# Running sixteen expert blocks inside the last two attention batches of an adaLN block with gated linear attention and a top-2 mixture of experts

## What was changed

The last turns of the pipeline are replaced by a list per engine (`drain`) that names each remaining piece with its batch and puts expert blocks between them. Sixteen blocks (EB = 16) are run in this way, out of rows of batches 0 to 5. They are full blocks only: their own table (`early_table`) counts the whole blocks that each expert has after six batches, and needs no padding. A second table (`late_table`) places the remaining 23 blocks behind those taken. TensorE's list has block 0 behind `p3_rank:6`; blocks 0 to 5 stand between the pieces of batch 7, and 6 to 15 behind them. GpSimd scatters batch 6 ahead of block 0's output, and batch 7 between the outputs of blocks 5 and 6.

For this the buffers of the blocks (`XR`, `Ids`, `W1b`, `XThi`, `XTlo`, `G`, `YS`) no longer lie over those of attention; `UT` and `At` share the space of `Ln1` and `Stmp` instead, with a wait each, and `Stage` is halved. In PSUM the transposed rows and the output of W2 have one buffer each instead of two (`psX`, `psY`), in the two banks of the scores. ScalarE changes its function table between exp and gelu four times among the first blocks. SyncE writes the padding behind the load of block 15.

```diff
+EARLY = B - 2
+EB = 16
+LATE = NBLK - EB
...
+        XR = [sb(f"XR{r}", [P, BH, RW]) for r in range(RING)]
+        Ids = [sb(f"Ids{r}", [P, BH, 2], U32) for r in range(RING)]
+        W1b = [sb(f"W1b{u}", [P, 2, HID], F32R) for u in range(2)]
+        XThi = [sb(f"XThi{u}", [P, BT], F32R) for u in range(2)]
+        XTlo = [sb(f"XTlo{u}", [P, BT], F32R) for u in range(2)]
+        G = [sb(f"G{u}", [P, KH, BT]) for u in range(2)]
+        YS = [sb(f"YS{r}", [P, BH, D]) for r in range(RING)]
...
-        Stage = sa("Stage", [P, 2, HID])
+        Stage = sa("Stage", [P, 1, HID])
...
+        UT = Ln1[0:LR, :]
...
-        At = sa("At", [P, C, D])
+        At = Stmp[:].rearrange("p a v -> p (a v)").rearrange("p (c d) -> p c d", c=C)
...
-        psX, psH, psY = (psA[0], psA[7]), (psA[1:3], psA[3:5]), psA[5:7]
+        psX, psY = psS1[:, 0:BT], psS0[:, 0:BT]
+        psH = ((pjA, pjB), (psK, psD))
...
+            for word in drain.split():
+                if ":" in word:
+                    name, b = word.split(":")
+                    piece[name](int(b), int(b) % 2)
+                else:
+                    blocks(word)
...
+            def early(word):
+                if word == "fill":
+                    a(0, 0, 0)
+                    a(1, 1, 0)
+                    b(0, 0, 0)
+                    return
+                first, _, end = word.partition("-")
+                for j in range(int(first), int(end or first) + 1):
+                    step(j, j % RING, j // RING, 2)
...
+            for u in range(2):
+                sp.wait_ge(s[f"scat{u}"], 16 * TOP * C * EARLY // 2)
+            sp.wait_ge(s["tab_row"], 1)
+            for j in range(EB):
+                next_load(j, j % RING)
+
             sp.wait_ge(s["pad_at"], 1)
             for e in range(E):
                 at = sp.value_load(PadAt[0:1, e:e + 1], min_val=e * REG, max_val=e * REG + N)
                 sp.dma_start(rows_dram[bass.ds(at, BT), :].rearrange("(j p) d -> p j d", p=P), pad).then_inc(s["pads"], 16)
 
...
-                load(first_row(j), r)
-
-            with sp.Fori(0, NBLK // RING - 1) as i:
+            sp.wait_ge(s["tab_row"], 2)
+            with sp.Fori(0, LATE // RING) as i:
                 for r in range(RING):
-                    next_load(i * RING + (RING + r), r)
-            for j in range(NBLK // RING * RING, NBLK):
...
+                     "p2_project:7 p3_scatter:6 p3_rows:7 0-5 p3_scatter:7 6-15", early,
...
+                nc.scalar.copy(OT[:, j, :], ((psT, psO) if last(b) else (psS0, psS1))[j][:]).then_inc(s["oT"], 1)
...
+                     "p2_keysT:7 p2_rows:7 p2_weights:7 p2_output01:7 p3_norm:6 p2_output23:7 p2_squares:7 p3_logits:6 "
+                     "p2_gbrow:7 p2_rms:7 p3_rank:6 gelu fill 0 p2_transpose0:7 p2_transpose1:7 1 2 exp p3_norm:7 gelu 3 "
+                     "p3_logits:7 4 5 exp p3_rank:7 gelu 6-15", early,
...
                 wait(dve, "rows_used", b)
+                wait(dve, "x2", b)
...
+                if isinstance(b, int) and b == EARLY - 1:
+                    wait(dve, "cnt_e", 1)
+                    v.tensor_copy(NbE[:, 0, :], psT[:, CNT:CNT + E]).then_inc(s["cnt_sb"], 1)
...
+            def early_table():
+
+                dve.wait_ge(s["w_lo"], E)
+                f, ends = NbE[:, 1, :], NbE[:, 2, :]
+                link(v.tensor_copy(NbI[:, 0, :], NbE[:, 0, :]))
+                link(v.tensor_scalar(NbI[:, 1, :], NbI[:, 0, :], BT.bit_length() - 1, None, ALU.logical_shift_right))
+                link(v.tensor_copy(f, NbI[:, 1, :]))
+                link(v.tensor_tensor_scan(ends, Ones[:, 0:E], f, 0.0, ALU.mult, ALU.add))
+                over = lambda a: a.rearrange("p (o e) -> p o e", o=1).to_broadcast([P, EB, E])
+                jn = Jn[:, 0:EB].rearrange("p (j o) -> p j o", o=1).to_broadcast([P, EB, E])
...
+                v.tensor_copy(Tab[:, 1, 0:EB], BlE[:, 0, :]).then_inc(s["tab_e"], 1)
+                link(v.tensor_tensor(LeE[:, 1, :, :], LeE[:, 0, :, :], over(f), ALU.mult))
...
+                v.scalar_tensor_tensor(Tab[:, 0, 0:EB], BlE[:, 2, :], float(BT), BlE[:, 3, :], ALU.mult, ALU.add).then_inc(s["tab_row"], 1)
...
+            def late_table():
+
+                took, before, ahead = NbE[:, 3, :], NbE[:, 4, :], NbE[:, 5, :]
+                link(v.tensor_scalar(took, NbE[:, 2, :], float(EB), None, ALU.min))
+                link(v.tensor_tensor(before, NbE[:, 2, :], NbE[:, 1, :], ALU.subtract))
+                link(v.tensor_scalar(before, before, float(EB), None, ALU.min))
+                link(v.tensor_tensor(took, took, before, ALU.subtract))
+                dve.wait_ge(s["cnt_ps"], 1)
...
+                link(v.tensor_tensor(Le[:, 0, :, :], over(Nb[:, 3, :]), jn, ALU.is_le))
+                link(v.tensor_reduce(Bl[:, 0, :], Le[:, 0, :, :], axis=AX.X, op=ALU.add))
+                v.tensor_scalar(Tab[:, 1, EB:], Bl[:, 0, :], float(E - 1), None, ALU.min).then_inc(s["tab_e"], 1)
+                link(v.tensor_tensor(Le[:, 1, :, :], Le[:, 0, :, :], over(ahead), ALU.mult))
...
+                v.tensor_scalar(Tab[:, 0, EB:], Bl[:, 1, :], float(SPARE), None, ALU.min).then_inc(s["tab_row"], 1)
...
+                     "p2_mask0:7 p2_mask1:7 p2_state:7 p3_stats:6 p2_rows:7 p2_rowgates:7 p3_norm:6 p2_mask2:7 p3_places:6 "
+                     "p2_mask3:7 table p3_rows:6 p2_squares:7 p3_logits:6 p3_rank:6 p3_counts:6 fill p2_rms:7 p3_softmax:6 "
+                     "p3_slots:6 0 1 p2_project:7 p3_stats:7 2 p3_norm:7 3 p3_places:7 p3_rows:7 4 p3_logits:7 p3_rank:7 "
+                     "p3_counts:7 5 p3_softmax:7 p3_slots:7 table2 6-15", early,
...
+                if last(b):
+                    wait(pe, "slot", b)
                 wait(pe, "pt", C * b + C)
-                for j, ps in enumerate((psS0, psS1)):
+                for j, ps in enumerate((psT, psO) if last(b) else (psS0, psS1)):
...
+                if isinstance(b, int) and b in (EARLY - 1, B - 1):
+                    mm(psT[:, CNT:CNT + E], Ones[:], Count[:, C, :], start=True, stop=True).then_inc(s["cnt_e" if b < B - 1 else "cnt_ps"], 1)
...
-            pe.wait_ge(s["slot"], B)
-            mm(psT[:, 0:E], Ones[:], Count[:, C, :], start=True, stop=True).then_inc(s["cnt_ps"], 1)
-
-            pe.wait_ge(s["tab_e"], 1)
-            pe.wait_ge(s["w_lo"], E)
-            pe.wait_ge(s["w2_in"], 16)
-            pe.wait_ge(s["at_g"], B)
...
-                wait(pe, "xt_lo", j - 1)
+                wait(pe, "xt_lo", j)
                 for half in range(BH):
-                    ins = nc.tensor.transpose(psX[r % 2][:, half * P:(half + 1) * P], XR[r][:, half, 0:D], Id[:])
+                    ins = nc.tensor.transpose(psX[:, half * P:(half + 1) * P], XR[r][:, half, 0:D], Id[:])
...
-                wait(pe, f"ys{r % 2}", turn * (BH * RING // 2) + r // 2 * BH)
+                wait(pe, f"ys{(r + 1) % 2}", turn * (BH * RING // 2) + (r + 1) // 2 * BH)
...
+                if word == "fill":
+                    pe.wait_ge(s["tab_e"], 1)
+                    pe.wait_ge(s["w_lo"], E)
+                    pe.wait_ge(s["w2_in"], 16)
+                    pe.wait_ge(s["pt"], C * B)
+                    pe.wait_ge(s["vg"], C * B)
+                    pe.wait_ge(s["s_st"], 3 * B)
+                early_blocks(word)
...
+                     "p2_chunk1:7 p2_score2:7 p2_score3:7 p2_chunk2:7 p2_chunk3:7 p3_transpose:6 p3_logits:6 p3_rank:6 "
+                     "fill 0 p2_transpose:7 1 p2_project:7 2 3 p3_transpose:7 4 p3_logits:7 5 p3_rank:7 6-15", early,
...
+            pe.wait_ge(s["tab_e"], 2)
+            run_blocks(pe, step)
```

More of the change, by code:

```diff
@@ L39 @@
 NBLK = (TOP * N + E * (BT - 1)) // BT
-TURNS = (NBLK - 2) // RING
+EARLY = B - 2
+EB = 16
+LATE = NBLK - EB
+assert EB % RING == 0 and EB * BT <= TOP * T * EARLY - E * (BT - 1) + BT - 1
+TURNS = (LATE - 2) // RING
 POOL_OUT = (1, 5)
@@ L151, in build_program @@
         NbI = sa("NbI", [P, 2, E], I32)
-        Le = Stage[:].rearrange("p a n -> p (a n)")[:, 0:2 * NBLK * E].rearrange("p (a j e) -> p a j e", a=2, e=E)
-        Bl = sa("Bl", [P, 4, NBLK])
-        a_ctx.close()
[L156 to L162, removed]
+        Le = Stage[:].rearrange("p a n -> p (a n)")[:, 0:2 * LATE * E].rearrange("p (a j e) -> p a j e", a=2, e=E)
+        Bl = sa("Bl", [P, 4, LATE])
+        NbE = sa("NbE", [P, 6, E])
+        LeE = Stage[:].rearrange("p a n -> p (a n)")[:, 0:2 * EB * E].rearrange("p (a j e) -> p a j e", a=2, e=E)
+        BlE = sa("BlE", [P, 4, EB])
+        a_ctx.close()
         Y = sb("Y", [P, B, TOP, C, D])
@@ L215, in part, with pipeline @@
             return lambda b, u: piece(b, u, which)
-        def pipeline(eng, order, **piece):
+        def pipeline(eng, order, drain, blocks, **piece):
             steps = [(word[:-2], int(word[-2:])) for word in order.split()]
@@ L239, in pipeline @@
                     turn(i * 2 + (first + j), (first + j) % 2)
-            for t in range(first + 2 * pairs, B + behind):
```

(171 more changed lines are left out.)

43 lines of the change are left out of this document (6 added, 37 removed), and 4 rows, old and new, of the table y.

## The program it belongs to

```python
# x: (8, 512, 128); mod = silu(c) @ wmod gives six rows per batch: sa, ca, ga, sb, cb, gb
h = layernorm(x) * (1 + ca) + sa
q, k, v = h @ Wq, h @ Wk, h @ Wv                   # 4 heads, 32 wide (v: 64)
g = log_sigmoid(h @ gk_w1 @ gk_w2 + gk_b) / 16     # decay of the state
for t in range(512):                               # gated linear attention
    S = exp(g[t])[:, None] * S + k[t][:, None] * v[t][None, :]
    o[t] = q[t] @ S
o = o * rsqrt(mean(o * o) + 1e-5) * rms_w
x = x + ga * ((o * silu(h @ Wg)) @ Wo)
h = layernorm(x) * (1 + cb) + sb
p = softmax(h @ router_w.T)                        # 8 experts
w, idx = top_k(p, 2)
x = x + gb * sum over the two experts e: w[e] * (gelu(h @ w1[e].T) @ w2[e].T)
```

## The kernel as it stood

| | |
|---|---|
| median of three runs | 516.49 us |
| the profiled execution | 516.64 us, of which the span is 514.4 us |
| busy over the span | TensorE 383.2 us (75%), VectorE 350.6 (68%), ScalarE 247.8 (48%), GpSimd 251.5 (49%) |
| chain that ended last | TensorE 57%, VectorE 19%, issue 10%, ScalarE 7%, DMA 3%, GpSimd 2% |

### Its profile

The page is one execution under the profiler, slowest core; times in us unless marked ns, Lnnn a source line. Parts: engine busy times, 40 slices in busy tenths (PEclk is TensorE's granted clock), DMA queues, the critical chain, the costliest instruction groups (busy, mean ns, idle before and its releaser), DMA issues.

```text
span 514.4 us, 8799 instructions
## 1 busy us (share of the span) xinstructions
PE 383.2 (75%) x2304; PEld 315.8 (61%) x2305; DVE 350.6 (68%) x928; ACT 247.8 (48%) x501; POOL 251.5 (49%) x271
## 2 busy tenths in 40 slices
PE   3849598697696895995986773219999999999400
PEld 1236285555664773864755663209999999999400
DVE  2354678999979989989999866614555555555157
ACT  2665757847648459358478130005444444444000
POOL 4021135266374383474472633533667666766633
PEclk9969779799689599597797955558999999999955
DMA  7600000010010010010010000242222222221097
GB/s 217 203 0 23 0 0 22 0 34 31 1 43 20 1 43 20 10 43 8 18 55 1 32 10 17 64 129 58 75 72 68 80 69 76 64 77 45 8 271 218
DMA packets 34917, 28.64 MB, mean 56 GB/s; under 512 B 4653, under 2 KB 30656, under 8 KB 34768
## 3 DMA queue, kind: packets, MB, share of 16 engines
q1 hardware_dynamic: 30352, 19.92, 14.2%
q0 software_dynamic: 4544, 8.47, 5.0%
HBM read 16.62 MB, written 12.67 MB: 57 GB/s over the span
## 4 chain that ended last, share of the span: by engine, by line
PE 57%; DVE 19%; issue 10%; ACT 7%; DMA 3%; POOL 2%; SPq 1%; DVEq 0%; POOLq 0%; ACTq 0%
PE ps L1181 13%; PE ps L1038 6%; PE ps L1054 5%; PE ps L1167 4%; PE ps L1168 4%; PE ps L1169 4%; PE ps L1052 2%; PE ps L1023 2%; DVE KT L744 2%; PE ps L1076 2%; PE ps L1005 2%; PE ps L1153 2%; PE ps L1069 2%; PE ps L1009 2%; PE ps L1002 2%
## 5 line engine op out<-in xcount | busy, mean ns | idle before, releaser
L456 POOL DMA_INDIRECT expert_out<-YS,Ids x78 | 81.5, 1045 | 31.8 <-issue 31.4
L1181 PE MATMUL ps<-W,G 128*128 x624 | 75.9, 275 | 0.0
L440 POOL DMA_INDIRECT expert_rows<-HR,SlotI x64 | 64.3, 1005 | 21.6 <-issue 21.3
L1181 PEld LDWEIGHTS ps<-W,G 128*128 128x128 f32 x624 | 73.1, 192 | 0.0
L640 ACT ACTIVATE G<-ps 128x512 f32<-128x512 f32 x78 | 46.7, 598 | 17.1 <-PE ps L1169 12.7
L647 ACT CAST XThi<-ps 128x256 fp32r<-128x256 f32 x39 | 14.5, 372 | 74.3 <-PE ps L1153 74.3
L969 DVE TENSOR_SCALAR YS<-ps,Ids 128x128 f32<-128x128 f32 x78 | 23.8, 347 | 36.5 <-PE ps L1181 36.5
L1167 PE MATMUL ps<-XThi,W1b 128*128 128x256 f32 x156 | 48.0, 308 | 0.4 <-DVE XTlo L963 0.4
L1168 PE MATMUL ps<-XTlo,W1b 128*128 128x256 f32 x156 | 44.5, 285 | 0.0
L1169 PE MATMUL ps<-XThi,W1b 128*128 128x256 f32 x156 | 44.4, 285 | 0.0
L405 POOL TENSOR_TENSOR QE<-Q,ExpQ 128x512 f32<-128x512 f32 x8 | 13.6, 1701 | 60.8 <-ACT ExpQ L554 46.9
(11 more groups left out here) (186 smaller groups left out, 896.3 us busy)
## 6 DMA issues: line engine op xcount, KB each, us to landing
XR<-expert_rows SPq DMA_DIRECT2D x39, 130.0 KB, 2.2
Y<-expert_out SPq DMA_DIRECT2D x16, 256.0 KB, 5.3
Stage<-in_w1T SPq DMA_DIRECT2D x8, 256.0 KB, 2.9
W<-in_w2T SPq DMA_DIRECT2D x1, 2048.0 KB, 9.1
out<-X SPq DMA_DIRECT2D x8, 256.0 KB, 3.5
expert_out<-YS,Ids POOLq DMA_INDIRECT x78
expert_rows<-PadRow SPq DMA_DIRECT2D x9, 130.0 KB, 2.8
expert_rows<-HR,SlotI POOLq DMA_INDIRECT x64, 2.4
```

Source lines behind the costliest of these rows:

```text
L440: nc.gpsimd.indirect_dma_start(rows_dram, bass.IndirectOffsetOnAxis(ap=SlotI[u][:, k, c:c + 1], axis=0), HR[u][:, k, c, :], None, bounds_c ...
L456: nc.gpsimd.indirect_dma_start(y_dram, bass.IndirectOffsetOnAxis(ap=Ids[r][:, half, 0:1], axis=0), YS[r][:, half, :], None, bounds_check=T ...
L1181: ins = mm(psY[r % 2][:, half * D:(half + 1) * D], G[r % 2][:, k, t], w2, start=(k == 0), stop=(k == KH - 1))
```

## Measured

New time over old: 0.983, so faster.

The kernel after takes 507.17 us (median of four runs, 506.29 to 508.76), beside 516.15 us for the kernel before in the same comparison: a ratio of 0.983, interval 0.9811 to 0.985. The change saves 9.0 us. The profiled execution has a span of 505.7 us, against 514.4 us.

A forecast was written before the change was run, and what follows sets the result against it. Before, TensorE idled in batch 7's chain, stood 16.00 us, then ran blocks full; in the mixed stretch VectorE was to be the limit. 516.5 less 20 for early blocks, plus 5 for GpSimd, gave 501.5 us, range 493 to 509.

The forecast's parts named there:

- The early start, near 311 us: Block 0 on TensorE: after W1's last low part (300.6 us), 4 us for table links, 2.5 us load, then batch 6's ranking.
- Seven blocks done near 352 us, worth about 20 us: End of batch 7's routing: some seven blocks done near 352 us, against one or two before, worth about 20 us.
- The mixed stretch is limited by VectorE, 38 to 42 us for blocks 0 to 5: Blocks among batch 7's pieces: VectorE's 7.18 us of 10 plus casts give 38 to 42 us, against 21 by TensorE.
- Four to six microseconds lost to GpSimd, the only term after 352 us: Block j+4 waits for block j's output to leave behind GpSimd's scatters: 4 to 6 us of the gain lost.
- GpSimd's scatters as a cost: Eight scatters, 10 us, stand twice among outputs that take 3 us of a block's 3.45, so GpSimd cannot catch up fast.
- Padding and block 16's load hide behind the blocks: Before block 16: padding and its load should hide behind blocks 12 to 15.
- The single buffers cost nothing: PSUM: single buffers cost nothing, since another block's matmuls lie between two uses.
- The way to slower, the mixed stretch at the lower clock: Six blocks take twice 21 us, eating the 20 us; GpSimd's 5 us on top, about 521 us; slower 0.05.

## Review

### Why the prediction was right, and which terms it mis-sized

The forecast was 501.5 us, in a range of 493 to 509, and faster; measured were 507.2 us, 9.0 us less than before. The main cause of the gain is that expert blocks run where TensorE otherwise idled in batch 7's chain and stood 16.0 us for tables, scatter, padding and first load. The first block starts at 310.0 us instead of 345.1 us, and by then the kernel after has opened eight blocks (block 7 at 343.3 us). With the same sixteen blocks, tables and buffers, but all blocks behind batch 7's last piece, the first block starts at 334.0 us and the kernel took 516.65 us (ratio 0.999); with batch 7's scatter moved ahead of the blocks as well it took 516.66 us (0.9998). In these two orders nothing is gained, so the gain of the change needs the blocks between the pieces.

- *The early start, near 311 us.* Right: first transposes at 310.0 us. The early table did wait for the last low part of W1 (it starts at 300.81 us). It took 2.8 us and not 4; what held block 0 last was batch 6's ranking, for whose counts TensorE stood 3.81 us, until 309.1 us.
- *Seven blocks done near 352 us, worth about 20 us.* Right: block 8's transposes start at 349.0 us against 370.4 us before, a lead of 21.4 us.
- *The mixed stretch is limited by VectorE, 38 to 42 us for blocks 0 to 5.* The length was right, the cause only in part. VectorE is busy 5.45 to 8.15 us of 10 there, and 5.1 us of the stretch are TensorE standing behind GpSimd: batch 6's eight scatters kept block 0's output until 329.5 us, and block 4 uses its buffers. From block 0 to block 8 the change takes 39 us, and 34 us with the scatters spread. So that the length came out right was partly luck: a stand that was not in it made up for a limit set too high.
- *Four to six microseconds lost to GpSimd, the only term after 352 us.* This is the step that failed. From the lead of 21.4 us at block 8 only 8.9 us are left at the end, 12.5 us lost. The late table alone stands TensorE for 5.7 us, as VectorE runs its small linked operations from 351.2 to 356.5 us with no block's low part among them; the forecast had no term for it. Behind that stand the granted clock is 0.50 from 358 to 364 us, and one block takes 6.2 us instead of 3.44, 2.7 us more. Waits for outputs on GpSimd then cost 1.4 us at block 12 (4.8 us for a block instead of 3.44) and 0.6 us at block 19, and the load of block 16 another 1.5 us.
- *GpSimd's scatters as a cost.* Right as a mechanism, and near in size, though its longest stand, 5.1 us, fell ahead of 352 us. With the scatters of batches 6 and 7 spread two by two among the outputs the kernel took 502.59 us (0.9739 against the change's 0.983, some 4.7 us), and TensorE's busy share from 330 to 340 us rose from 6.27 to 9.84 us of 10.
- *The late table, without a term.* With the table cut into five parts alone the kernel took 505.13 us (0.977), since the blocks were then held 6.7 us by an output behind batch 7's scatters. With the scatters spread and the table cut it took 498.71 us (0.9644), 3.9 us less than with the scatters spread alone.
- *Padding and block 16's load hide behind the blocks.* Nearly: TensorE waits 1.4 us for that load, and not at all with the scatters spread and the table cut.
- *The single buffers cost nothing.* Nearly. The output of W2 waits for its buffer once, 0.8 us. The long stands are written down at the transposes, which need the other single buffer, but the W1 matmuls behind them need the same low part of VectorE; by the program's order a second buffer would have given back at most one pair of transposes, 0.4 to 0.7 us, of each stand. No run tried it.
- *The way to slower, the mixed stretch at the lower clock.* It didn't come: the granted clock was 0.50 ahead of the blocks and 0.68 from 310 to 320 us, then 1.00, 0.83, 1.00 and 0.87 in steps of 10 us. After that start it fell behind each long stand of TensorE, not through the stretch. The price of 20 us was also too high by the forecast's own numbers: six blocks at twice 21 us take 42 us, which is the length that the sum already gave them, so only batch 7's own matmuls, 2.66 us of 10 or some 11 us, would have come on top (an estimate).

Where 26.2 of the 35.1 us went, from the rows of the kernel after: TensorE is idle for 16.2 us between 310 and 400 us, it does some 6 us of batch 7's own matmuls there, and most of the remaining 4 us are the lower clock (0.91 from 310 to 400 us, against 0.97 in the first 90 us of the blocks before). The split of these last two is worked out from the trace and was not isolated by a run.

Three things stay open. Why the eleven microseconds of lead vanish so exactly when all blocks stand behind batch 7 was read from the waits, not tried piece by piece. Whether such an order would gain with the late table cut up, which stood TensorE 4.5 us in it, was not run. And the early table's wait for the last low part of W1 (2.0 us of VectorE in the kernel after, 5.0 us in the profiled run with the scatters spread and the table cut) was not taken away.

### What to carry to other kernels

When work is pulled forward into another stage's gaps, its lead has to be followed to the end, block by block: every engine that serves both stages in one order can take it back. Before such a change, list for each in-order queue the longest uninterrupted piece of the other stage (here eight scatters, 10 us, and a table of small linked operations, 5 us) and compare it with the slack of the ring of buffers (here four blocks deep, 3.44 us a block); pieces longer than that are worth cutting, and two such pieces one behind the other must both be cut before the time moves fully (here 0.9739 and 0.977 for either alone, 0.9644 for both, against 0.983).

### What the runs showed of the hardware that was not expected

A stand of 5.7 us costs more than its length. In the kernel after, the block behind it took 6.2 us instead of 3.44, with the granted clock at 0.50 from 358 to 364 us; with the late table cut up alone, the block behind the stand of 6.7 us took 4.7 us, with the clock at 0.50 from 366 to 368 us and 0.72 from 368 to 370 us. In the run with the scatters spread and the table cut, where no stand of a block was over 2.4 us, the clock still dipped to 0.83 from 350 to 360 us, behind ten microseconds in which TensorE was busy 6.88.

The clock also differs between executions of the same attention code. From 280 to 290 us it was 0.54 in the profiled run of the change, and 0.90 in that with all blocks behind batch 7, whose instructions up to there are the same. Differences of a microsecond or two between single profiles are therefore not read as effects.
